# An audio tower on one core: the front's second bank, a third buffer of products, stores ahead of the experts' weights, and slots laid anew

## The chip, the cores and the metric

One NeuronCore of a Trainium2 chip runs the whole program in one launch. Its engines run side by side, each with its own queue in program order: TensorE (PE, matrix products into PSUM), VectorE (DVE), ScalarE (ACT), GpSimd (POOL, which does not reach PSUM) and SyncE (SP, which only issues transfers). They wait for each other through semaphores. PSUM has 8 banks. The metric is the device time of one execution in microseconds, the median of several.

## What is computed

`x` is 8 batches of 375 tokens with 64 features; the first layer leaves T = 371 tokens and 128 features. Five layers follow each other, the last four each with a layer norm ahead and a residual:

```
h = relu(window of 5 tokens @ W + b), normalised over all batches and tokens   # tok
h = h + mamba(ln(h))        # 256 inner features, 16 states, scan over tokens
h = h + moe_top2(ln(h))     # one choice of 2 of 8 experts for a batch, gelu, 512 hidden
h = h + attention(ln(h))    # one head; one row (the lowest of batch 0) is masked
h = h + moe_choice(ln(h))   # each of 8 experts takes its best 92 tokens, gelu, 256 hidden
# the scan of mamba, for each of 256 x 16:
h_t = exp(dt_t * A) * h_t-1 + dt_t * u_t * B_t ;  y_t = sum over states of h_t * C_t
```

## The kernel before

**Turns.** The program is a software pipeline over the 8 batches. Turn n (n = 0 to 9) has 32 slots. In turn n the scan of batch n runs (turns 0 to 7), with the front of batch n + 1 (its layer norm, convolution, gates and dt), the experts' layer of batch n - 1 and the attention layer of batch n - 2. In turns 8 and 9 no scan is left; the last layer, 64 parts (8 batches times 8 experts), begins there between the remaining steps and then runs alone.

**The scan.** A batch has 16 units of 2 states (the first 8 for the lower 128 features, the others for the upper) and 8 groups g of 2 units. For a group GpSimd makes the drives (`drive_group`, dt * u * B for 4 states, L696). For a unit u ScalarE writes two decays exp(dt * A) into a pair of PSUM banks (`decay_unit`, L835; two pairs in turn), VectorE scans them in place (`scan_unit`, L1082) and multiplies by C into the buffer `read` (`times_c`, L1064, the product). A decay of unit u waits for product u - 2. When both products of a group are there, GpSimd adds four states to one (`add_group`, L705 and L707, the pair sums) and TensorE sums the group into the y bank with an identity (`add_group`, L1391, sum g), group 0 and 4 behind a product with the skip weights D (L1389). `read` has two buffers: the product of an even unit waits until the sum of the group two before it has been read. After sums 3 and 7 VectorE multiplies by the gate (`gate`, L1070; gate 0 and gate 1, and the last is run in the next turn, so "gate' 1").

**PSUM.** Four banks are the two pairs of the scan; one is the y bank; `f_bank` holds the front and some of the experts' tiles; `a_bank` the experts' layer and the front's second halves: the upper half of the convolution (xi1) and of the z product (z1), each read by a silu; `p_bank` the attention layer.

**The order** on each engine is written out by hand: an engine's slot of the scan comes first, then each chain (attention, experts, front, and in turn 7 the choice of tokens) goes on until its next step's slot is later than this one. The tables FRONT_AT, EXPERTS_AT, ATTENTION_AT, with variants for the last turns (_END_, _LAST_), give each step its slot on all engines; DRIVE_AT and PAIRS_AT order GpSimd, SUM_AT TensorE's sums, GATED_AT the gates. PARTS8_AT and PARTS9_AT place the parts of the last layer in turns 8 and 9. A slot isn't a time: an engine that waits holds all that stands behind it.

**The chains' steps** that are spoken of below. Front: mean, var, norm, xi0, xi1 (L1350), silu, z0, z1 (L1355), silu_z (L798), bc and bc_copy, dt, dtu. Experts: out (L1417) and h1, mean, center, var, norm, gate and top (the choice of two), wcol, mix, up and gelu, down, add. Attention: q, k, v, three scores with their max and exp, scale, diag, three turns (L1502, transposing the probabilities) each copied by ScalarE (`turned`, L919), attn (L1508) and add (L1189), mean4, center4, var4, norm4, router, top4, exp4, prob4, gates. SyncE's queue stores rows of B and C of the next batch to memory (`store_b`), loads them spread over all partitions (`load_b`, `load_c`), and loads the two chosen experts' weights (`load_experts`, behind the wait for the choice).

**ScalarE's tables.** Gelu is in one table, ln and exp in another; a switch is an instruction of its own (ACT_TABLE_LOAD). Within the experts' layer the way back is issued by hand behind the fourth gelu.

**The last layer.** A part is up (6 passes, L1533), gelu (L950), the gate's product (L1256), rounding (L955), a split into two halves of precision (GpSimd, L750, or VectorE) and down three parts later.

## Time and profile before

| | |
|---|---|
| median of 3 runs | 807.53 us (807.11 to 813.64) |
| the profiled execution | 810.27 us, its span 808.5 us |
| busy: PE, DVE, ACT, POOL | 608.1, 578.0, 537.6, 475.8 us |
| granted TensorE clock, mean | 0.867 of full speed |
| first scan of turn 0; of turn 1 | 51.6; 101.1 us |
| first scan of turns 2, 3, 4 | 158.4, 225.0, 289.6 us |
| first scan of turns 5, 6, 7 | 353.8, 413.6, 477.6 us |
| last scan's end | 537.5 us |
| first gate's product of the last layer (part 0) | 568.8 us |
| the same of part 13, part 32 | 638.5, 721.6 us |

The profiled execution's span runs from its first to its last instruction. A clock of 1.00 is the level of 2.4 GHz, 0.5 that of 1.2 GHz; a mean between them says how long each was held. In a timeline a row has its start, its length, the engine, the line, what is written and read, how many instructions are merged, and in brackets how long the engine had been idle and what ended that.

### The profile page before, as it was taken

What the parts mean: (1) busy time and instruction counts of PE and PEld (TensorE: products, weight loads), DVE (VectorE), ACT (ScalarE), POOL (GpSimd) and SP (SyncE); (2) the same over time, 40 slices, a digit from 0 to 9 for tenths busy, and PEclk for the clock granted to TensorE, in tenths of its full rate; (3) what the DMA queues carried; (4) which work ended last, traced back from release to release, by engine and by line L of the source; (5) the groups of instructions that cost most, each with busy time, mean ns of one, the idle gap of its engine ahead of it and who ended that gap; (6) DMA issues with size and microseconds to landing.
All of it is one profiled execution on the core that took longest, in us unless ns stands there. A gap on an engine that the chain in (4) does not pass through costs nothing. (4 is left out here: it accounts for less than half of the span.)

```text
span 808.5 us, 7622 instructions
## 1 busy us (share of the span) xinstructions
PE 608.1 (75%) x2128; PEld 390.9 (48%) x2128; DVE 578.0 (71%) x990; ACT 537.6 (66%) x962; POOL 475.8 (59%) x338
## 2 busy tenths in 40 slices
PE   7646385787777877878778866866788776979998
PEld 4323142344444444444444433432565666878897
DVE  2348889788798689689889789992442455338986
ACT  2266366766867767767967765543866858586675
POOL 0069987967777857777877768624232333543333
PEclk9768577997998899899999797785889988989999
DMA  5062613503501620530630630130100000000000
GB/s 146 0 250 94 226 38 144 210 3 121 207 38 59 227 82 30 213 124 0 244 124 0 236 133 0 53 114 9 53 0 10 13 1 8 10 21 11 9 13 20
DMA packets 17608, 66.58 MB, mean 82 GB/s; under 512 B 2822, under 2 KB 6430, under 8 KB 17502
## 3 DMA queue, kind: packets, MB, share of 16 engines
q1 hardware_dynamic: 17278, 65.87, 23.1%
q8 instruction: 17, 0.28, 0.1%
q10 hardware_dynamic: 288, 0.23, 0.1%
q14 instruction: 25, 0.20, 0.1%
HBM read 62.38 MB, written 2.18 MB: 80 GB/s over the span
## 5 line engine op out<-in xcount | busy, mean ns | idle before, releaser
L1082 DVE TENSOR_TENSOR_SCAN psum<-psum,scan_area 128x371 f32<-128x371 f32 x256 | 223.8, 919 | 42.0 <-POOL scan_area L684 19.4
L696 POOL TENSOR_TENSOR scan_area<-carried,b_area 128x1484 f32<-128x1484 f32 x63 | 193.3, 3072 | 58.0 <-DVE psum L1082 57.8
L835 ACT ACTIVATE psum<-carried,neg_a 128x371 f32<-128x371 f32 x256 | 135.0, 564 | 59.0 <-DVE scan_area L1064 58.7
L1064 DVE TENSOR_TENSOR scan_area<-psum,c_area 128x742 f32<-128x742 f32 x128 | 118.5, 926 | 21.4 <-PE psum L1391 19.8
L705 POOL TENSOR_TENSOR scan_area<-scan_area 128x742 f32<-128x742 f32 x64 | 96.1, 1502 | 52.9 <-DVE scan_area L1064 52.9
L1256 DVE TENSOR_TENSOR hid_g<-hid,psum 128x742 f32<-128x742 f32 x64 | 59.3, 927 | 87.6 <-ACT hid L950 50.4
L1533 PE MATMUL psum<-x_parts,weights_hi 128*128 128x372 f32 x256 | 88.6, 382 | 7.2 <-ACT gates_hl L938 4.3
L950 ACT ACTIVATE hid<-psum,vecs 128x371 f32<-128x371 f32 x128 | 66.1, 568 | 39.1 <-PE psum L1533 38.7
L1391 PE MATMUL psum<-scan_area,ident 128*128 128x371 f32 x128 | 61.5, 567 | 25.1 <-POOL scan_area L707 25.0
L1443 PE MATMUL psum<-xn,expert 128*128 128x371 f32 x128 | 55.5, 536 | 25.9 <-ACT hid L879 11.5
L707 POOL TENSOR_TENSOR scan_area<-scan_area 128x371 f32<-128x371 f32 x64 | 62.3, 973 | 5.0
L750 POOL TENSOR_TENSOR hid_low_own<-hid_g,hid_hi 128x371 fp32r<-128x371 f32 x32 | 28.9, 926 | 53.5 <-ACT hid_hi L955 53.5
L1533 PEld LDWEIGHTS psum<-x_parts,weights_hi 128*128 128x128 f32 x256 | 51.6, 206 | 14.0 <-DVE hid_g L1256 4.4
L955 ACT ACTIVATE hid_hi<-hid_g 128x742 fp32r<-128x742 f32 x64 | 52.7, 823 | 8.2 <-DVE hid_g L1256 8.2
L1350 PE MATMUL psum<-front_area,w_conv 128*128 128x371 f32 x128 | 48.4, 530 | 5.0 <-ACT front_area L786 5.0
L1391 PEld LDWEIGHTS psum<-scan_area,ident 128*128 128x128 f32 x128 | 27.7, 225 | 48.8 <-POOL scan_area L707 32.5
L1502 PE MATMUL psum<-diag,probs 128*128 128x128 f32 (+1 forms) x144 | 32.5, 384 | 23.4 <-ACT diag L914 14.0
L1450 PE MATMUL psum<-hid,expert 128*128 128x371 f32 x128 | 43.8, 484 | 5.8 <-ACT hid L879 5.7
L879 ACT ACTIVATE hid<-psum,expert 128x371 f32<-128x371 f32 x64 | 35.1, 570 | 19.4 <-PE psum L1443 18.6
L1443 PEld LDWEIGHTS psum<-xn,expert 128*128 128x128 f32 x128 | 23.2, 202 | 49.1 <-ACT hid L879 23.1
L1533 PE MATMUL psum<-hid_hi,weights_hi 128*128 128x372 f32 x128 | 44.9, 350 | 1.1 <-DVE hid_low_own L1269 0.8
L1533 PE MATMUL psum<-x_parts,weights_low 128*128 128x372 f32 x128 | 45.2, 353 | 0.0
(225 smaller groups left out, 1247.9 us busy)
## 6 DMA issues: line engine op xcount, KB each, us to landing
b_area<-b_dram SPq DMA_DIRECT2D x32, 742.0 KB, 5.7
c_area<-c_dram SPq DMA_DIRECT2D x32, 742.0 KB, 4.4
expert<-moe SPq DMA_DIRECT2D x16, 514.5 KB, 4.0
weights_raw<-moe_w SPq DMA_DIRECT2D x4, 512.0 KB, 5.8
x_area<-xn SPq DMA_DIRECT2D x8, 185.5 KB, 6.0
out<-out_sb SPq DMA_DIRECT2D x8, 185.5 KB, 1.9
x_area<-x_t SPq DMA_DIRECT2D x1, 562.5 KB, 6.1
x_area<-x_t SPq DMA_DIRECT2D x1, 561.0 KB, 8.2
```

Of the source, the lines that this page charges most:

```text
L696: pool.tensor_tensor(drive[g % 2], dtu[i][:, half:half + 1, :].to_broadcast([P, GROUP, T]), b_rows[:, GROUP * states:GROUP * (states + 1), ...
L705: pool.tensor_tensor(r[:, 0:2, :], r[:, 0:2, :], r[:, 2:4, :], ALU.add).then_inc(pairs_added.sem, 1)
L707: pool.tensor_tensor(r[:, 0, :], r[:, 0, :], r[:, 1, :], ALU.add).then_inc(pairs_added.sem, 1)
L835: act.activation(ring[u % 2][:, k, 0:T], dt[i][:, half, :], ACT.Exp, scale=neg_a[:, at:at + 1])\
L950: ins = act.activation(hid1[e % 2][:, f, :], banks[:, f, 0:T], ACT.Gelu, bias=vec(k))
L955: act.activation(hid1_hi[e % HID].bitcast(F32R), hid1_g[e % 2], ACT.Copy)\
L1064: dve.tensor_tensor(read[u // 2 % 2][:, UNIT * (u % 2):UNIT * (u % 2 + 1), :], ring[u % 2][:, :, 0:T], c_rows[:, UNIT * states:UNIT * (sta ...
L1082: ins = dve.tensor_tensor_scan(h, h, drive[u // 2 % 2][:, UNIT * (u % 2) + k, :], 0.0, ALU.mult, ALU.add)
L1256: dve.tensor_tensor(hid1_g[e % 2], hid1[e % 2], gate_rows[:, 0:T].unsqueeze(1).to_broadcast([P, 2, T]), ALU.mult)\
L1391: mm(y_bank[:, 0:T], ident[:, :], read[g % 2][:, 0, :], start=False, stop=last)\
L1443: mm(place[:, 0:T], w[:, W1_AT + P * m:W1_AT + P * (m + 1)], xn2[:, :], start=True, stop=True).then_inc(a_mm.sem, 1)
L1533: ins = mm(out, w.bitcast(F32R), x.bitcast(F32R), start=(start and k == 0), stop=(stop and k == 2))
```

## The change

- The front's second halves (xi1, z1) are written to the y bank instead of `a_bank`, and read there. xi1 waits for gate' 1 of the batch two back, which is the last reader of that bank; the first sum of a batch (half 0) waits until ScalarE has read z1 of the next batch. `out` of the experts, which used to wait for that, doesn't any more.
- `read` has three buffers; group g of batch b takes buffer (8 b + g) mod 3, so the product of an even unit waits for the sum of the group three before it. The third buffer takes 5.9 KB a partition; what lies behind it in memory moves.
- `store_b` of the next batch stands ahead of `load_experts` on SyncE's queue; the two choices are now read from memory one by one, each ahead of its own transfer.
- All tables of slots are new.

```diff
+        READS = 3
-        scan_area = first_sb("scan_area", [P, 4, GROUP * T])
+        scan_area = first_sb("scan_area", [P, 2 + READS, GROUP * T])
-        read = [by_state(scan_area[:, 2 + i, :]) for i in range(2)]
+        read = [by_state(scan_area[:, 2 + i, :]) for i in range(READS)]
...
-        sb("to_c_area", [P, 352])
+        sb("to_c_area", [P, 352 + (READS - 2) * GROUP * T])
...
-        read_summed = signal("read_summed", NG, head=2)
+        read_summed = signal("read_summed", NG, head=READS)
...
-        SUM_AT = (10, 17, 20, 23, 28, 29, 35, 38)
+        SUM_AT = (13, 16, 18, 25, 27, 30, 37, 37)
-        SUM_END_AT = (10, 17, 20, 23, 28, 29, 30, 32)
+        SUM_END_AT = (14, 14, 23, 23, 26, 31, 35, 35)
...
+        def read_of(b, g):
+            return read[(NG * b + g) % READS]
...
-                chosen = [sp.value_load(top_i[0:1, j:j + 1], min_val=0, max_val=E - 1) for j in range(2)]
-                sp.sem_clear(experts_known)
-                for j, e in enumerate(chosen):
+                for j in range(2):
+                    e = sp.value_load(top_i[0:1, j:j + 1], min_val=0, max_val=E - 1)
+                    if j == 0:
+                        sp.sem_clear(experts_known)
...
             for n in range(2, B - 1):
+                store_b(n + 1, 1 - n % 2)
                 load_experts(n - 1)
                 loads(n + 1, 1 - n % 2, lambda: keep_rest(n - 2))
...
-                    act.activation(zs[i][:, half, :], (f_bank, a_bank)[half][:, 0:T], ACT.Silu).then_inc(f_read.sem, 1)
+                    act.activation(zs[i][:, half, :], (f_bank, y_bank)[half][:, 0:T], ACT.Silu).then_inc(f_read.sem, 1)
...
-                    wait(dve, read_summed, b, u // 2 - 1)
+                    wait(dve, read_summed, b, u // 2 + 1 - READS)
...
-                if b >= 3:
-                    wait(pe, a_read[0], b - 2, 0)
-                conv(1, a_bank[:, 0:T])
+                if b >= 2:
+                    wait(pe, y_gated_ready, b - 2, 2)
+                conv(1, y_bank[:, 0:T])
...
-                gates(1, a_bank[:, 0:T])
+                gates(1, y_bank[:, 0:T])
...
                     wait(pe, y_gated_ready, b, half)
+                    if half == 0 and b + 1 < B:
+                        wait(pe, f_read, b + 1, F_Z + 2)
...
                 yield places["out"]
                 wait(pe, y_gated_ready, b, 2)
-                if b + 2 < B:
-                    wait(pe, f_read, b + 2, F_Z + 2)
```

Three places in the order. First TensorE in turn 4, from k (`qkv_sb`, 128x371) to bc (`w_bc`); `w_conv` is xi0 and xi1, `diag_d` with the `ident` behind it is sum 0, `w_in_sb` z0 and z1, `w_out_sb` the experts' out, `k_t,q_t` a score. Before:

```order
L1474 MATMUL psum<-xn,qkv_sb 128x371
L1350 MATMUL psum<-front_area,w_conv 128x371 x4
L1478 MATMUL psum<-qkv_sb,xn 128x128 x3
L1350 MATMUL psum<-front_area,w_conv 128x371 x4
L1389 MATMUL psum<-carried,diag_d 128x371
L1391 MATMUL psum<-scan_area,ident 128x371
L1355 MATMUL psum<-front_area,w_in_sb 128x371 x2
L1494 MATMUL psum<-k_t,q_t 128x371
L1417 MATMUL psum<-y_gated,w_out_sb 128x371 x2
L1422 MATMUL psum<-h,mean_mat 128x371
L1375 MATMUL psum<-carried,w_bc 128x371 x2
```

And of the change, with its own line numbers:

```order
L1482 MATMUL psum<-xn,qkv_sb 128x371
L1358 MATMUL psum<-front_area,w_conv 128x371 x8
L1486 MATMUL psum<-qkv_sb,xn 128x128 x3
L1425 MATMUL psum<-y_gated,w_out_sb 128x371 x2
L1363 MATMUL psum<-front_area,w_in_sb 128x371 x2
L1502 MATMUL psum<-k_t,q_t 128x371
L1430 MATMUL psum<-h,mean_mat 128x371
L1399 MATMUL psum<-carried,diag_d 128x371
L1401 MATMUL psum<-scan_area,ident 128x371
L1383 MATMUL psum<-carried,w_bc 128x371 x2
```

Sum 0 went from ahead of the z pair to behind it, the first score and the experts' mean; out came ahead of the z pair.

Second VectorE at the end of turn 4, from scan 14 on (`psum<-psum,scan_area` is a scan, `scan_area<-psum,c_area` a product, `r_max` and `r_cent` are top4, `r_sum` to `r_prob` prob4, `h_1` the experts' second add). Before:

```order
L1082 SCALAR_TENSOR_TENSOR psum<-psum,scan_area 128x371 x2
L1064 TENSOR_TENSOR scan_area<-psum,c_area 128x742
L1082 SCALAR_TENSOR_TENSOR psum<-psum,scan_area 128x371 x2
L1203 TENSOR_REDUCE r_max<-psum 128x3
L1205 TENSOR_TENSOR r_cent<-psum,r_max 128x24
L1209 TENSOR_REDUCE r_sum<-psum 128x3
L1211 RECIPROCAL r_inv<-r_sum 128x3
L1213 TENSOR_TENSOR r_prob<-psum,r_inv 128x24
L1139 SCALAR_TENSOR_TENSOR h_1<-psum,w_col,h_1 128x371
L1064 TENSOR_TENSOR scan_area<-psum,c_area 128x742
```

And of the change:

```order
L1090 SCALAR_TENSOR_TENSOR psum<-psum,scan_area 128x371 x2
L1211 TENSOR_REDUCE r_max<-psum 128x3
L1213 TENSOR_TENSOR r_cent<-psum,r_max 128x24
L1072 TENSOR_TENSOR scan_area<-psum,c_area 128x742
L1090 SCALAR_TENSOR_TENSOR psum<-psum,scan_area 128x371 x2
L1217 TENSOR_REDUCE r_sum<-psum 128x3
L1219 RECIPROCAL r_inv<-r_sum 128x3
L1221 TENSOR_TENSOR r_prob<-psum,r_inv 128x24
L1147 SCALAR_TENSOR_TENSOR h_1<-psum,w_col,h_1 128x371
L1072 TENSOR_TENSOR scan_area<-psum,c_area 128x742
```

The two operations of top4 went from behind scan 15 to ahead of product 14.

Third ScalarE in turn 8, where the last layer begins (`gates_hl` is the typing of the gates, `probs` an exp of the attention, `e_square` the experts' square, `psum<-psum,eps_col` and `psum<-psum` their ln and exp, `hid<-psum,vecs` the gelus of a part, two each). Before:

```order
L938 ACTIVATE gates_hl<-gates_raw 16x1484
L909 ACTIVATE probs,s_sum<-psum,s_bias 128x371
L942 ACTIVATE x_parts<-x_area 128x371
L950 ACT_TABLE_LOAD
L950 ACTIVATE hid<-psum,vecs 128x371 x2
L850 ACTIVATE e_square<-e_centered 128x371
L854 ACT_TABLE_LOAD
L854 ACTIVATE psum<-psum,eps_col 128x371
L856 ACT_TABLE_LOAD
L856 ACTIVATE psum<-psum 128x371
L909 ACTIVATE probs,s_sum<-psum,s_bias 128x371
L950 ACT_TABLE_LOAD
```

And of the change:

```order
L946 ACTIVATE gates_hl<-gates_raw 16x1484
L858 ACTIVATE e_square<-e_centered 128x371
L917 ACTIVATE probs,s_sum<-psum,s_bias 128x371
L862 ACTIVATE psum<-psum,eps_col 128x371
L864 ACTIVATE psum<-psum 128x371
L917 ACTIVATE probs,s_sum<-psum,s_bias 128x371
L950 ACTIVATE x_parts<-x_area 128x371
L958 ACT_TABLE_LOAD
L958 ACTIVATE hid<-psum,vecs 128x371 x4
```

The square, ln, exp and the second exp of the attention went from behind the first part's gelus to ahead of them, and three table loads are gone there.

## Rows read from the trace of the kernel before

**Rows 1.** Stretches: us, then each engine's busy us (instructions), granted clock, DMA
```profile
51.50:101.10 49.60, 24.07 (x48) 10.89 (x48) 43.11 (x51) 26.24 (x47) 47.46 (x28) 0.64 0.54 198
...
289.60:353.80 64.20, 50.90 (x154) 28.04 (x153) 52.48 (x90) 47.27 (x90) 47.02 (x27) 0.89 0.33 116
353.80:413.60 59.80, 45.46 (x156) 24.97 (x155) 52.35 (x90) 47.26 (x90) 47.75 (x27) 1.00 0.34 124
...
568.80:638.50 69.70, 55.55 (x247) 43.74 (x247) 24.36 (x50) 52.86 (x84) 22.11 (x25) 0.92 0.07 22
638.50:721.60 83.10, 63.02 (x298) 54.92 (x297) 42.19 (x83) 60.33 (x96) 34.15 (x38) 0.89 0.02 7
721.60:808.50 86.90, 80.15 (x434) 73.06 (x433) 71.83 (x112) 58.83 (x100) 31.69 (x34) 0.99 0.04 15
```

**Rows 2.** The page's costliest groups: busy us, mean ns | idle before, releaser
```profile
L1064 DVE TENSOR_TENSOR scan_area<-psum,c_area 128x742 f32<-128x742 f32 x128 | 118.5, 926 | 21.4 <-PE psum L1391 19.8
...
L1391 PE MATMUL psum<-scan_area,ident 128*128 128x371 f32 x128 | 61.5, 567 | 25.1 <-POOL scan_area L707 25.0
```

**Rows 3.** Timeline of VectorE (DVE), turn 4, second half
```profile
329.20 0.54 DVE L1189 TENSOR_TENSOR tok_y<-h,psum 128x371 f32<-128x371 f32 x1 [2.78 <-PE psum L1508]
330.51 0.93 DVE L1064 TENSOR_TENSOR scan_area<-psum,c_area 128x742 f32<-128x742 f32 x1 [0.76 <-PE psum L1391]
...
340.27 1.76 DVE L1082 TENSOR_TENSOR_SCAN psum<-psum,scan_area 128x371 f32<-128x371 f32 x2 [2.31 <-ACT psum L835]
...
348.71 0.93 DVE L1064 TENSOR_TENSOR scan_area<-psum,c_area 128x742 f32<-128x742 f32 x1 [3.23 <-PE psum L1391]
349.60 1.76 DVE L1082 TENSOR_TENSOR_SCAN psum<-psum,scan_area 128x371 f32<-128x371 f32 x2
...
351.91 0.18 DVE L1209 TENSOR_REDUCE r_sum<-psum 128x3 f32<-128x24 f32 x1 [0.26 <-ACT psum L923]
```

**Rows 4.** Timeline of ScalarE (ACT), turn 4: the decays
```profile
339.60 2.06 ACT L835 ACTIVATE psum<-carried,neg_a 128x371 f32<-128x371 f32 x4
...
348.93 2.06 ACT L835 ACTIVATE psum<-carried,neg_a 128x371 f32<-128x371 f32 x4
```

**Rows 5.** Turn 4: ScalarE reads the z pair; TensorE's attention product
```profile
306.35 1.11 ACT L798 ACTIVATE carried<-psum 128x371 f32<-128x371 f32 x2 [0.52 <-PE psum L1355]
...
325.09 4.08 PE L1508 MATMUL psum<-probs_t,v_sb 128*128 128x371 f32 x6 [0.58 <-ACT probs_t L919]
```

**Rows 6.** Turn 1: two rows of VectorE, one of ScalarE
```profile
117.14 0.93 DVE L1064 TENSOR_TENSOR scan_area<-psum,c_area 128x742 f32<-128x742 f32 x1 [1.86 <-PE psum L1391]
...
122.44 0.93 DVE L1082 TENSOR_TENSOR_SCAN psum<-psum,scan_area 128x371 f32<-128x371 f32 x1
...
120.08 1.07 ACT L835 ACTIVATE psum<-carried,neg_a 128x371 f32<-128x371 f32 x2
```

**Rows 7.** Turn 7: rows of GpSimd (POOL), TensorE (PE) and VectorE
```profile
504.83 1.50 POOL L705 TENSOR_TENSOR scan_area<-scan_area 128x742 f32<-128x742 f32 x1
506.41 0.97 POOL L707 TENSOR_TENSOR scan_area<-scan_area 128x371 f32<-128x371 f32 x1
...
505.00 1.65 PE L1502 MATMUL psum<-diag,probs 128*128 128x128 f32 x6 [1.95 <-ACT diag L914]
507.23 1.65 PE L1502 MATMUL psum<-diag,probs 128*128 128x128 f32 x6 [0.58 <-ACT probs_t L919]
...
515.78 0.54 DVE L1189 TENSOR_TENSOR tok_y<-h,psum 128x371 f32<-128x371 f32 x1
```

**Rows 8.** Groups of ScalarE from 565 us on
```profile
L950 ACT ACT_TABLE_LOAD x12 | 15.4, 1283 | 0.2
...
L854 ACT ACT_TABLE_LOAD x1 | 1.3, 1283 | 0.0
```

**Rows 9.** Chain of waits in the end: start us, us, what
```profile
573.55 1.28 ACT L950
...
574.85 1.03 ACT hid L950 x2
```

More of the change, by code:

```diff
@@ L358, in audio_tower @@
-        EXPERTS_AT = dict(out=12, h1=10, mean=9, center=11, square=11, var=17, rs=13, norm=14, gate=21, top=15,
-                          exp=15, pair=18, wcol=23, weigh=21, mix=23, up0=(9, 28, 0, 13), gelu0=(8, 11, 0, 10),
-                          down0=7, add0=26, up1=(18, 11, 9, 14), gelu1=(26, 16, 10, 16), down1=29, add1=30)
-        ATTENTION_AT = dict(mean3=5, center3=0, square3=0, var3=2, rs3=1, norm3=2, q=6, q_copy=2, k=6, k_copy=5, v=7,
-                            v_copy=8, low=9, lowest=0, score=(12, 16, 19), top=(10, 12, 14), exp=(10, 13, 14),
-                            scale=15, diag=12, turn=(22, 0, 2), turned=(9, 17, 18), attn=9, add=20, mean4=23,
-                            center4=21, square4=23, var4=28, rs4=26, norm4=27, router=29, top4=30, exp4=30, prob4=0,
-                            gates=31, gates_copy=14)
@@ L366, in audio_tower @@
-        EXPERTS_END_AT = dict(out=10, h1=10, mean=11, center=11, square=12, var=13, rs=11, norm=14, gate=15, top=15,
-                              exp=16, pair=16, wcol=17, weigh=18, mix=20, up0=(20, 21, 22, 23),
-                              gelu0=(20, 21, 22, 23), down0=18, add0=25, up1=(25, 26, 27, 28), gelu1=(25, 26, 27, 28),
-                              down1=29, add1=30)
-        ATTENTION_END_AT = dict(mean3=2, center3=1, square3=2, var3=3, rs3=4, norm3=5, q=6, q_copy=6, k=7, k_copy=7,
-                                v=8, v_copy=9, low=10, lowest=9, score=(10, 12, 14), top=(10, 12, 14),
-                                exp=(11, 13, 15), scale=16, diag=16, turn=(17, 18, 19), turned=(17, 18, 19), attn=20,
-                                add=20, mean4=21, center4=21, square4=22, var4=23, rs4=24, norm4=25, router=28,
-                                top4=28, exp4=29, prob4=29, gates=30, gates_copy=30)
@@ L375, in audio_tower @@
-        ATTENTION_LAST_AT = dict(mean3=0, center3=1, square3=2, var3=3, rs3=4, norm3=5, q=6, q_copy=6, k=7, k_copy=7,
-                                 v=8, v_copy=9, low=9, lowest=9, score=(10, 12, 14), top=(10, 12, 14),
-                                 exp=(11, 13, 15), scale=16, diag=16, turn=(17, 18, 19), turned=(17, 18, 19), attn=20,
-                                 add=20, mean4=21, center4=21, square4=22, var4=23, rs4=24, norm4=25, router=28,
-                                 top4=28, exp4=29, prob4=29, gates=30, gates_copy=30)
@@ new lines, in audio_tower @@
+        ATTENTION_AT = dict(mean3=0, center3=0, square3=0, var3=3, rs3=1, norm3=2, q=8, q_copy=2, k=8, k_copy=7, v=11,
+                            v_copy=8, low=11, lowest=8, score=(12, 15, 17), top=(10, 12, 14), exp=(11, 13, 15),
+                            scale=15, diag=15, turn=(23, 23, 23), turned=(17, 17, 18), attn=23, add=20, mean4=23,
+                            center4=21, square4=22, var4=24, rs4=27, norm4=27, router=29, top4=28, exp4=31, prob4=30,
+                            gates=30, gates_copy=31)
@@ new lines, in audio_tower @@
+        EXPERTS_END_AT = dict(out=6, h1=8, mean=7, center=10, square=11, var=12, rs=12, norm=14, gate=17, top=14,
+                              exp=18, pair=18, wcol=20, weigh=18, mix=20, up0=(20, 21, 23, 23),
+                              gelu0=(20, 21, 21, 22), down0=24, add0=24, up1=(25, 26, 26, 27), gelu1=(25, 26, 26, 27),
+                              down1=28, add1=31)
+        ATTENTION_END_AT = dict(mean3=2, center3=6, square3=9, var3=4, rs3=9, norm3=7, q=7, q_copy=9, k=8, k_copy=9,
+                                v=11, v_copy=10, low=9, lowest=6, score=(11, 11, 13), top=(12, 12, 14),
+                                exp=(12, 13, 16), scale=15, diag=17, turn=(18, 18, 19), turned=(18, 18, 19), attn=21,
+                                add=24, mean4=23, center4=24, square4=22, var4=24, rs4=24, norm4=26, router=28,
+                                top4=29, exp4=31, prob4=31, gates=30, gates_copy=31)
@@ new lines, in audio_tower @@
+        ATTENTION_LAST_AT = dict(mean3=0, center3=0, square3=2, var3=3, rs3=4, norm3=4, q=6, q_copy=5, k=7, k_copy=5,
+                                 v=8, v_copy=6, low=17, lowest=17, score=(9, 11, 16), top=(9, 11, 14),
+                                 exp=(10, 14, 14), scale=14, diag=14, turn=(17, 18, 20), turned=(17, 18, 18), attn=20,
+                                 add=19, mean4=20, center4=19, square4=19, var4=22, rs4=22, norm4=25, router=29,
+                                 top4=25, exp4=30, prob4=28, gates=31, gates_copy=31)
@@ L560, in loads @@
             def loads(n, i, before_last):
-                store_b(n, i)
                 for g in range(GROUPS):
```

36 lines of the change are left out of this document (21 added, 15 removed).

## Prediction

> **What bounds the kernel now.** I read the table of stretches first, one row for each turn of the scan and for three pieces of the end [rows 1], then the timelines of VectorE, ScalarE, TensorE and GpSimd inside single turns. Turns 2 to 6 all look like turn 4, so one of them, times five, carries that part. In turn 4 VectorE is busy 52.48 of 64.20 us: no engine is full, VectorE comes nearest, and its waits are the time to be had. Turn 0 is different: GpSimd is busy 47.46 of 49.60 us. The end has two regimes: 568.8 to 721.6, where 32 of the 64 parts of the last layer run between the steps of the last two batches (no engine over 80% busy), and 721.6 to 808.5, where the other 32 run nearly alone and TensorE is busy 80.15 of 86.90 us. The change doesn't touch the last.
>
> The waits of turn 4 [rows 3]: 2.78 us for the attention product of TensorE, 0.76 us for group sum 3, 2.31 us for decay 13, 3.23 us for group sum 5, 0.26 us for exp4. The two on sums are what a third buffer of products acts on: over the run 19.8 us of VectorE's waits before products end on a sum [rows 2].
>
> **The y bank and the third buffer (first half of a turn).** The second half of the next batch's silu pair now goes through the y bank, so group 0 of a batch, which also lives there, starts only when that bank has been read. In turn 4 the read ends at 306.35 + 1.11 = 307.46 [rows 5]; the sum can only follow that. With two buffers product 4 would wait for it; with three, product 6 does, two units later (64.2/16 = 4 us each). Cost 0, gain the small wait of product 4. That wait is largest in turn 1, 1.86 us [rows 6]. Without it and with `out` moved ahead of the z pair, scan 6 can start when decay 6 is there, 120.08 + about 0.6 = 120.7, not at 122.44: at most 1.7 us, I take **1.6** and 0.2 for the turn's end, -1.8. In turn 4 the same gain is about 0.4 us and is lost at once: the chain scale, diag, three turns, attention product starts 0.4 us earlier, but decay 9 and the gate's exp now stand ahead of the first copy `turned` on ScalarE. So the 2.78 us stay.
>
> **Second half of a turn.** Behind the attention product at 329.2 [rows 5] product 10 no longer waits (0.76), mean4 stands ahead of sum 3, and gate 0 is moved behind scan 12. VectorE would be a microsecond ahead. But ScalarE sets the pace: between decay 12, which waits for product 10, and decay 13 at 339.60 stand a square, the mix, a table load, four gelus and another load [rows 4]; nothing in that chain gets shorter. It starts 0.65 to 0.76 us earlier, and 0.65 is what arrives. The 3.23 us on sum 5 are nearly worth nothing: product 14 will need only sum 4 and run at 345.5, but scan 15 needs decay 15, on ScalarE at 348.93 behind four more gelus and two loads; its first half lands at 349.5, and scan 15 starts at 349.60 today [rows 3]. Gain 0.1. At the turn's end the first two router operations move into that wait and exp4's 0.26 goes: from scan 15's end, 351.36, to the third operation, 351.91, that is 0.55, of which I take 0.35. Sum 0.65 + 0.1 + 0.35 = **1.1 us a turn, times five -5.5**. Bounds: 0, if the chain on ScalarE swallows all, and 9.1 a turn (2.78 + 0.76 + 2.31 + 3.23), if every wait went.
>
> The Trainium skill ("Perfetto Trace Analysis", section on optimization strategy) says that a gap that repeats on the engine that should be saturated can mean too few buffers for the next tile. The 0.76 and 3.23 us are such gaps; by that rule the third buffer gives back 4.0 us in such a turn, by the rows of ScalarE 0.8.
>
> **Turn 0**: GpSimd is full, the order drive 7 before dtu only moves its wait: -0.5 (bounds 0 and -2.1, its idle time [rows 1]).
>
> **Turn 7** gets worse. SUM_END_AT puts sums 2 and 3 at 23, which on TensorE is ahead of the three turns; sum 3 needs the pair sums of group 3, on GpSimd now behind drive 5, at 504.83 to 507.38 [rows 7]. The first turn runs at 505.00 today. It will run after the sum (two passes of 0.57 us [rows 2]), at about 508.5, 3.5 us later. VectorE reaches the add without a wait today (515.78); one more round of the choice (1.2 us) and gate 0 (0.5 us) now stand ahead of it, which leaves about 1.8 us of new wait, less 0.3 carried from its first half: **+1.5**. Bounds 0 and +3.5.
>
> **The end.** On ScalarE, laying the steps of the two chains together saves switches between the gelu table and the ln/exp table: in the program's order 28 loads become 21, counted from that of the first part. Before, after the first part come two loads for ln and exp and one back to gelu; now ln and exp of the variance stand ahead of the first gelu. A load is 1.283 us [rows 8], and such loads stand in the chain of waits [rows 9]: 7 x 1.283 = 9.0 us of ScalarE, of 113 us it is busy in 152.8 [rows 1]. Not all lie on the path, and some steps now stand back to back with no part between to cover the trip from engine to engine. I take 0.6 of them, **-5.3**. gate' 1 of batch 7 comes 0.5 us later (behind two fewer rounds but a later product 15), hidden behind the attention chain, which starts as before. Bounds: -12 and +17 (below).
>
> The Trainium skill ("ScalarE: Activation LUTs", on what a table load costs) adds to the 1.28 us a drain that brings a switch to 2.66 us; by that estimate seven loads are 18.6 us and the end's term -11. In the rows of this trace the next activation starts 0.02 us behind the load (573.55 + 1.28, then 574.85), so the sum goes by 1.283.
>
> **The experts' weights**: rows of B and C go to memory ahead of the wait for the chosen experts on SyncE's queue. No wait of VectorE in turn 4 ends on a transfer [rows 3]: 0. If cover were gone it would be the two stores, under 1 us.
>
> **Sum**: -1.8 - 5.5 - 0.5 + 1.5 - 5.3 = -11.6 us. The profiled execution took 810.27 us (span 808.5): 798.7. The median of the runs is 807.53, 2.7 lower; the same sum from there gives 795.9. I predict **796**.
>
> **Rivals.**
> A. ScalarE eats the turns too: the 0.65 and 0.35 don't arrive, and the loads saved were covered. What speaks for it: both late waits of a turn end on ScalarE already. Left are turn 1, turn 0 and a part of the end, against turn 7: about -2, **805**.
> B. The clock. Turn 5 is 59.80 us at clock 1.00, turn 4 64.20 at 0.89 [rows 1]: in turn 4 the attention product ran at 1.2 GHz, 4.08 us, after a stretch in which TensorE had little work between the turns, in turn 5 at 2.4. If the new order keeps the high level in the three more of turns 2, 3, 4 and 6: 796 - 3.5 x 4.4 = **781**. Against it: the gaps ahead of the turns stay. It can go the other way for turn 5, +4.4, still within 801.
> C. The buffer rule in full: all 19.8 us [rows 2] less about 3 counted above come back: 796 - 17 = **779**. Against it: decay 15.
> D. Slower: bare steps. In turns 8 and 9 `turned` 1 and 2, exp 1 and 2, add and center4, norm4 and top4 are laid back to back, some nine places. A bare trip TensorE, ScalarE, TensorE is from 505.00 to 507.23, 2.2 us [rows 7]. Nine make 20 us; if only 3 us of loads pay for it, the end is +17, with the scan's -6 in all +11: **818**. It decides against the change from about seven bare trips on the path (6 + 9 = 15 us).
> That the change does nothing is not likely to be seen; it would be A.
>
> **Chances.** Forecast 0.44 (790 to 802), A 0.22, B 0.10, C 0.09, D 0.15. About 1% (8 us) is what a measurement can tell from no change. Under 799.5: 0.37 of the forecast's 0.44, B and C: 0.56. Over 815.6: D, 0.15. Within: 0.29. The range reaches down to C and up past A to 811, which leaves out most of D and little else.
>
> **What would show it.** Right: product 14 starts without a wait in turns 2 to 6 and scan 15 waits some 3 us for decay 15; turn 4 near 63 us at the same clock; the add of turn 7 waits 2 us; 21 loads from the first part on, and 568.8 to 721.6, 152.8 us, shorter by 5. Wrong: turns at clock 1.00 (B); scan 15 without a wait (C); parts of turn 9 farther apart than today's 83.1/19 = 4.4 us with TensorE waiting for `turned` or exp (D).

## The result, and the profile after

The changed kernel takes **773.46 us** (median of 4 runs, 772.8 to 776.67); the kernel before took 808.4 us beside it. The ratio is 0.957, with an interval of 0.952 to 0.962. The forecast was 796 us, range 779 to 811. The direction was right; the size was not. The time fell by 4.3%, three times the forecast, and lies below the range.

These are the stretches of the changed kernel, as in [rows 1]: turns 0, 4, 5, 6 and 7, then from the last scan to the first part of the last layer, and the three pieces of the end. Behind the length of a stretch stand the busy times of TensorE's matmuls, its weight loads, VectorE, ScalarE and GpSimd, then the granted clock and the DMA's share and rate.

```profile
51.20:98.30 47.10, 24.51 (x48) 10.99 (x48) 43.06 (x52) 26.96 (x49) 45.18 (x26) 0.64 0.56 208
280.60:342.70 62.10, 51.28 (x154) 28.78 (x154) 52.09 (x90) 47.08 (x90) 47.04 (x27) 0.86 0.36 120
342.70:403.70 61.00, 48.99 (x155) 27.57 (x155) 51.97 (x90) 47.07 (x90) 47.76 (x27) 0.92 0.36 122
403.70:465.70 62.00, 50.86 (x154) 28.46 (x152) 52.05 (x90) 47.13 (x90) 46.64 (x27) 0.86 0.33 119
465.70:531.90 66.20, 46.59 (x116) 24.83 (x116) 59.97 (x113) 35.76 (x70) 39.30 (x23) 0.74 0.18 59
531.90:558.10 26.20, 18.77 (x50) 10.33 (x49) 12.08 (x28) 9.74 (x18) 11.11 (x21) 0.75 0.06 19
558.10:616.10 58.00, 51.50 (x239) 40.45 (x238) 23.56 (x50) 43.93 (x75) 21.59 (x24) 0.96 0.08 26
616.10:686.40 70.30, 61.34 (x311) 53.20 (x310) 40.92 (x83) 57.77 (x94) 34.33 (x38) 0.95 0.03 8
686.40:771.00 84.60, 77.47 (x423) 70.69 (x421) 70.74 (x112) 58.45 (x100) 31.64 (x34) 1.00 0.05 15
```

And these two are of the kernel before, its turn 7 and what follows up to the first part:

```profile
477.60:537.50 59.90, 42.88 (x118) 22.77 (x118) 57.91 (x105) 35.64 (x69) 38.67 (x23) 0.80 0.20 69
537.50:568.80 31.30, 18.80 (x36) 9.23 (x36) 13.51 (x35) 7.87 (x15) 10.65 (x21) 0.53 0.03 9
```

Set beside each other (the start of each turn's first scan bounds a turn; parts 0 to 31 are mixed with the last batches, 32 to 63 run alone):

| stretch | before, us | after, us | difference | forecast |
|---|---|---|---|---|
| turn 0 | 49.5 | 47.1 | -2.4 | -0.5 |
| turn 1 | 57.3 | 56.3 | -1.0 | -1.8 |
| turns 2 to 6 | 319.1 | 311.0 | -8.1 | -5.5 |
| turn 7 | 59.9 | 66.2 | +6.3 | +1.5 |
| last scan to part 0 | 31.3 | 26.2 | -5.1 | 0 |
| parts 0 to 12 (turn 8) | 69.7 | 58.0 | -11.7 | -5.3 for both |
| parts 13 to 31 (turn 9) | 83.1 | 70.3 | -12.8 | |
| parts 32 to 63 | 86.9 | 84.6 | -2.3 | 0 |

From the start to the last scan's end 5.6 us are saved, where 6.3 were forecast. That this total fits is luck: turn 7 is 4.8 us worse than forecast, turns 2 to 6 are 2.6 us better and turn 0 is 1.9 us better. The end is 31.9 us shorter where 5.3 were forecast. Some 2 us of that have only moved: VectorE is busy 57.91 us in turn 7 before and 59.97 after, the two rounds of the choice that now run ahead of the last scan.

The page's costliest groups, which answer to [rows 2]; the third is the gate product of the last layer's parts, all 64 of them:

```profile
L1072 DVE TENSOR_TENSOR scan_area<-psum,c_area 128x742 f32<-128x742 f32 x128 | 118.2, 923 | 1.9
L1401 PE MATMUL psum<-scan_area,ident 128*128 128x371 f32 x128 | 56.5, 535 | 15.6 <-POOL scan_area L715 15.6
L1264 DVE TENSOR_TENSOR hid_g<-hid,psum 128x742 f32<-128x742 f32 x64 | 59.3, 926 | 52.6 <-ACT hid L958 28.2
```

The last of these was, in the kernel before:

```profile
L1256 DVE TENSOR_TENSOR hid_g<-hid,psum 128x742 f32<-128x742 f32 x64 | 59.3, 927 | 87.6 <-ACT hid L950 50.4
```

Of the 87.6 us before, 12.0 stand at parts 32 to 63; of the 52.6 after, 10.8. The products of the scan no longer wait (1.9 us of idle time against 21.4). VectorE in turn 4 shows where that went, as [rows 3] did for before:

```profile
318.75 0.54 DVE L1197 TENSOR_TENSOR tok_y<-h,psum 128x371 f32<-128x371 f32 x1 [2.95 <-PE psum L1516]
...
321.06 0.54 DVE L1202 TENSOR_TENSOR a_centered<-tok_y,psum 128x371 f32<-128x371 f32 x1 [0.93 <-PE psum L1520]
...
326.98 0.54 DVE L1078 TENSOR_TENSOR y_gated<-carried,psum 128x371 f32<-128x371 f32 x1 [1.01 <-PE psum L1401]
...
330.78 1.76 DVE L1090 TENSOR_TENSOR_SCAN psum<-psum,scan_area 128x371 f32<-128x371 f32 x2 [2.42 <-ACT psum L843]
...
337.17 0.18 DVE L1211 TENSOR_REDUCE r_max<-psum 128x3 f32<-128x24 f32 x1 [1.19 <-PE psum L1528]
...
339.16 1.76 DVE L1090 TENSOR_TENSOR_SCAN psum<-psum,scan_area 128x371 f32<-128x371 f32 x2 [0.75 <-ACT psum L843]
```

The add still waits 2.95 us and decay 13 still costs 2.42. The 3.23 us on sum 5 are gone, and 1.19 us on the router's product and 0.75 us on decay 15 stand in their place. Decay 15 is on ScalarE at 338.49, so scan 15 starts with it, as the forecast said.

### The profile page after: what moved, and what is told of

Same layout as the page of the kernel before. It is cut to its first block and busy times, and to the rows that moved or that the text cites. A ratio compares the mean times of both kernels' runs of the same rounds, so it can differ in the third digit from the quotient of the medians.

```text
span 771.0 us, 7624 instructions
## 1 busy us (share of the span) xinstructions
PE 603.5 (78%) x2128; PEld 388.8 (50%) x2128; DVE 573.2 (74%) x990; ACT 526.5 (68%) x955; POOL 475.8 (62%) x338
## 5 line engine op out<-in xcount | busy, mean ns | idle before, releaser
L1264 DVE TENSOR_TENSOR hid_g<-hid,psum 128x742 f32<-128x742 f32 x64 | 59.3, 926 | 52.6 <-ACT hid L958 28.2
L1541 PE MATMUL psum<-x_parts,weights_hi 128*128 128x372 f32 x256 | 84.7, 366 | 6.1 <-ACT hid L958 2.0
L1401 PE MATMUL psum<-scan_area,ident 128*128 128x371 f32 x128 | 56.5, 535 | 15.6 <-POOL scan_area L715 15.6
L1541 PEld LDWEIGHTS psum<-x_parts,weights_hi 128*128 128x128 f32 x256 | 49.2, 196 | 13.3 <-DVE hid_g L1264 5.0
L1458 PE MATMUL psum<-hid,expert 128*128 128x371 f32 x128 | 45.7, 500 | 6.9 <-ACT hid L887 6.8
L1401 PEld LDWEIGHTS psum<-scan_area,ident 128*128 128x128 f32 x128 | 26.2, 213 | 36.9 <-POOL scan_area L715 22.2
L1451 PEld LDWEIGHTS psum<-xn,expert 128*128 128x128 f32 x128 | 25.5, 214 | 37.9 <-ACT hid L887 18.7
```

The source lines that it names most:

```text
L1264: dve.tensor_tensor(hid1_g[e % 2], hid1[e % 2], gate_rows[:, 0:T].unsqueeze(1).to_broadcast([P, 2, T]), ALU.mult)\
L1401: mm(y_bank[:, 0:T], ident[:, :], read_of(b, g)[:, 0, :], start=False, stop=last)\
L1451: mm(place[:, 0:T], w[:, W1_AT + P * m:W1_AT + P * (m + 1)], xn2[:, :], start=True, stop=True).then_inc(a_mm.sem, 1)
L1541: ins = mm(out, w.bitcast(F32R), x.bitcast(F32R), start=(start and k == 0), stop=(stop and k == 2))
```

## Experiments

All numbers below are medians of 4 timed runs (10 for the third buffer), with the ratio to the kernel before measured beside it. Medians of the kernel before scatter from 808 to 813 between sets; runs of one variant of after lie within 5.5 us of one another, so I compare their medians with the 773.46 us of after, and don't read anything into 1 or 2 us. Slot tables are numbers that set where in a turn a step stands on its engine's queue.

**1. Is it the end or the turns?** Edit: in the kernel after, the six tables of the end as before.

```diff
...
-        PARTS8_AT = (9, 13, 13, 15, 17, 17, 18, 20, 20, 24, 25, 25, 26, 31)
-        PARTS9_AT = (0, 2, 4, 6, 8, 8, 10, 12, 12, 12, 15, 16, 17, 18, 20, 22, 24, 24, 26, 30)
+        PARTS8_AT = (9, 11, 13, 14, 15, 16, 18, 19, 20, 22, 24, 26, 28, 30)
+        PARTS9_AT = (0, 1, 5, 7, 8, 10, 11, 12, 13, 14, 16, 17, 18, 19, 21, 22, 23, 25, 26, 29)
...
```

(The other four are EXPERTS_END_AT, ATTENTION_END_AT, ATTENTION_LAST_AT and SECOND_CHOICE_AT.)

> The changed kernel with the six tables of the end (EXPERTS_END, ATTENTION_END, ATTENTION_LAST, PARTS8, PARTS9, SECOND_CHOICE) put back to those of before. Theory 1, the layout of the end carries the gain (the profiled span from the last scan's end on went from 271.0 to 239.1 us, the scan part only by 5.6): about 800 us, ratio 0.99, and the end near 270 us. Theory 2, the end is shorter because of what came before it (y bank, third buffer, turn 7): ratio stays near 0.96, end near 240 us.

Measured: 800.49 us, ratio 0.988 (0.982 to 0.994). The other way round, the kernel before with only these six as after:

> The kernel before with only these six tables of the end new. Theory 1: about 780 us, ratio 0.965, the end near 242 us. Theory 2: no change, ratio 1.0. If both this and the run with the end's tables put back show a part of it, the two parts depend on each other.

Measured: 782.92 us, ratio 0.963 (0.957 to 0.970). The six tables are worth 27 us from either side, and the rest of the change 9 us. This is the term that the forecast put at 5.3.

**2. Which turn of the end?** Turn 8's three tables as before (PARTS8_AT, EXPERTS_END_AT, ATTENTION_END_AT), then turn 9's other three:

```diff
...
-        SECOND_CHOICE_AT = (0, 3, 4, 4, 4, 7, 9, 10, 19, 19, 21, 21, 21)
+        SECOND_CHOICE_AT = (2, 3, 4, 5, 6, 7, 8, 9, 10, 11, 15, 13, 14)
...
```

> The changed kernel with the tables of turn 8 alone put back (EXPERTS_END, ATTENTION_END, PARTS8). Theory 1a, table loads of ScalarE (five of the seven saved are in turn 8, 1.28 us each): 6 us slower than the changed kernel, about 780. Theory 1b, how steps and parts interleave, so that the whole trip between engines counts: 12 us or more slower, about 788.

> The changed kernel with the tables of turn 9 alone put back (ATTENTION_LAST, PARTS9, SECOND_CHOICE). Theory 1a, table loads (two): 2.6 us slower, about 776. Theory 1b, interleaving: 10 us or more slower, about 785. My own rival of bare steps (turn 9 laid worse): faster than the changed kernel.

Measured: 785.71 us (0.969, 0.964 to 0.974), +12 us, and 786.83 us (0.969, 0.964 to 0.974), +13 us. The two add up to 25.6 of the 27. The program has 66 loads of ScalarE's tables after; with turn 8's old tables it has 71, with turn 9's 68, before 73.

**3. What a load costs on this path.** Eight loads are added in turn 8, between the two GELUs of a part:

```diff
                     ins = act.activation(hid1[e % 2][:, f, :], banks[:, f, 0:T], ACT.Gelu, bias=vec(k))
+                    if f == 0 and b * E + e in (2, 5, 8, 11):
+                        act.preload_act_table_set(LN_EXP)
```

> The kernel after with eight table loads of ScalarE added in turn 8: in each of the last layer's parts 2, 5, 8 and 11 the other function table is loaded between the two GELUs, and GELU's is loaded again (66 loads become 74). Theory 1a (ScalarE's loads lie on the path there; they are what the new turn 8 saves): 8 x 1.283 = 10.3 us, so about 783.5 us, and the first 13 parts take 68 us instead of 58.0. Theory 1b (what counts there is the order of matmuls and gates; the loads are mostly hidden): under 4 us, at most 777 us.

Measured: 784.74 us (0.968, 0.961 to 0.974), +11.3 us or 1.41 us a load; the first 13 parts take 69.0 us instead of 58.0. The timeline of ScalarE at one of these parts shows two of them:

```profile
581.88 0.57 ACT L958 ACTIVATE hid<-psum,vecs 128x371 f32<-128x371 f32 x1
582.45 1.28 ACT L960 ACT_TABLE_LOAD   x1
583.74 1.28 ACT L958 ACT_TABLE_LOAD   x1
585.03 0.57 ACT L958 ACTIVATE hid<-psum,vecs 128x371 f32<-128x371 f32 x1
```

The next activation starts 0.01 us behind the load, and the program pays all of the 1.283 us; the runs can't tell 1.41 from that. Nothing covers ScalarE at these four parts. If a load saved elsewhere were worth as much as one added here, the five of turn 8 would be 7 of its 12 us, and the two of turn 9 would be 3 of its 13. That is an estimate: the saved loads stood at other places, and the next experiment loses nearly as much without a load more. By the page "ScalarE: Activation LUTs" of the Trainium skill (section on what a table load costs, 2.66 us with the drain) eight loads are 21 us by estimate; the measurement decides for 11.3.

**4. Turn 8's batch steps or its parts?** Only the tables of the last batches' own steps as before, the parts' places as after (66 loads):

```diff
-        EXPERTS_END_AT = dict(out=6, h1=8, mean=7, center=10, square=11, var=12, rs=12, norm=14, gate=17, top=14,
+        EXPERTS_END_AT = dict(out=10, h1=10, mean=11, center=11, square=12, var=13, rs=11, norm=14, gate=15, top=15,
...
```

> The kernel after with turn 8's two tables for the last batches' own work (experts of batch 7, attention of batch 6) as before, and the parts' places and all else as after; 66 loads as in after. If the places of the parts carry turn 8's 12 us (with the five loads they save), this one stays within 3 us of after, 771 to 776 us. If the batches' own steps carry them, it is near the 785.7 us of the kernel with all three tables old.

Measured: 784.32 us (0.968, 0.961 to 0.974), +10.9 us without one load more. With the parts' places old too, and five loads more, it was +12.2. So the old steps cost most of turn 8's 12 us beside the new places of the parts, and the five loads hardly show on top of that (1.4 us). The parts' places of turn 8 were not put back alone, so how the 12 us split is not shown. In the profiled execution the first part comes 30.3 us behind the last scan instead of 26.2, and parts 0 to 12 take 65.8 us instead of 58.0. VectorE's gate products wait for TensorE from 558 to 616 us, 18.9 us in 5 times (6.8 in 3 in the kernel after):

```profile
DVE hid_g L1264 <- PE psum L1557: 18.9, 5, 8.4
```

**5. Turn 9's tables one by one**: only the parts' places as before, only the last attention's, only the second choice's. The PARTS9_AT and SECOND_CHOICE_AT lines are those of the diffs above. Of attention's table the first line is:

```diff
-        ATTENTION_LAST_AT = dict(mean3=0, center3=0, square3=2, var3=3, rs3=4, norm3=4, q=6, q_copy=5, k=7, k_copy=5,
+        ATTENTION_LAST_AT = dict(mean3=0, center3=1, square3=2, var3=3, rs3=4, norm3=5, q=6, q_copy=6, k=7, k_copy=7,
...
```

> The kernel after with only turn 9's places of the parts as before (66 loads). Turn 9's three tables together are worth 13 us. If the parts' places carry them, 784 to 787 us; if attention's or the choice's steps do, 771 to 777 us.

> The kernel after with only turn 9's table of the last attention as before (66 loads). It moves low (the small half of the chunk sums) ahead again, from slot 17 to 9, and holds add, mean4 and var4 back by a slot or two. If attention's steps carry turn 9's 13 us, 784 to 787 us; if the parts' places do, 771 to 777 us; a third each if it is the three together, about 777 us.

> The kernel after with only turn 9's places of the second choice as before. With the parts' places alone or attention's alone as before the time rose by 19.6 and 20.4 us, more than the 13.4 us of the three together, so turn 9's tables fit one another and each in the wrong company stalls the queues. The choice runs on VectorE alone, and nothing but its own last step is waited for early in turn 9: if that reading holds, this one costs under 4 us, 773 to 777 us. If the choice's rounds too hold back the attention's and the parts' steps behind them on VectorE, 780 us or more.

Measured: 793.08 us (0.978, 0.972 to 0.985), 793.91 us (0.979, 0.972 to 0.985) and 779.35 us (0.961, 0.955 to 0.967): +19.6, +20.4 and +5.9 us, where all three together are +13.4. All three fell outside the ranges that were expected, the third by under 1 us. The tables have no prices that add up; each fits the others of its set. The waits of TensorE in turn 9 with only the attention's table old show what happens in a mixed company:

```profile
PE psum L1479 <- DVE xn L1158: 8.0, 1, 8.0
```

and the timeline of VectorE beside it, in the same kernel:

```profile
623.19 0.93 DVE L1264 TENSOR_TENSOR hid_g<-hid,psum 128x742 f32<-128x742 f32 x1 [1.50 <-ACT hid L958]
...
629.93 0.93 DVE L1264 TENSOR_TENSOR hid_g<-hid,psum 128x742 f32<-128x742 f32 x1 [4.73 <-ACT hid L958]
...
634.37 0.54 DVE L1158 TENSOR_TENSOR xn<-a_centered,psum 128x371 f32<-128x371 f32 x1
```

VectorE stands 4.73 us at the gate product of a part, then runs three rounds of the choice; the normalized tokens (L1158) that the q product of TensorE waits for are queued behind them, and behind the q product stand all matmuls of the next parts.

**6. One number.** In that kernel `norm3` goes from slot 5 to 4, ahead of that gate product:

```diff
-        ATTENTION_LAST_AT = dict(mean3=0, center3=1, square3=2, var3=3, rs3=4, norm3=5, q=6, q_copy=6, k=7, k_copy=7,
+        ATTENTION_LAST_AT = dict(mean3=0, center3=1, square3=2, var3=3, rs3=4, norm3=4, q=6, q_copy=6, k=7, k_copy=7,
```

> The kernel after with turn 9's table of the last attention as before but for one number: norm3 at slot 4, as after, where the table of before has 5 (793.9 us with 5). With 5, TensorE waits 8.0 us at the q product for VectorE's normalized tokens (L1158), ScalarE then 6.1 us for q, and parts 13 to 32 take 88.6 us instead of 70.3. If it is the place of this one step behind a part's gate product on VectorE that stalls both queues, the 8.0 us go and at least as much of the time: at most 786 us. If the table as a whole is what is late, it stays above 790 us.

Measured: 785.22 us (0.969, 0.963 to 0.976), 8.7 us back. VectorE's row is now

```profile
624.81 0.54 DVE L1158 TENSOR_TENSOR xn<-a_centered,psum 128x371 f32<-128x371 f32 x1 [2.41 <-ACT psum L902]
```

Then the same number set back to 5 in the kernel after, and set to 4 in the kernel with all three old tables:

> The kernel after with one number changed the other way: norm3 of turn 9 at slot 5, as before, where after has 4. On VectorE this puts a part's gate product and three rounds of the choice ahead of the normalized tokens, on which the q product of TensorE waits. If that place is what counts whatever the rest of the table is, +8 to +10 us: 781 to 784 us. If it only counts in the company of the other old numbers, 773 to 777 us.

> The kernel after with turn 9's three tables as before but norm3 at slot 4 instead of 5. In this company the number moves the normalized tokens ahead of one round of the choice only (1.2 us), and no part's gate product stands between: 0 to -1.5 us against the 786.8 us with 5, 785 to 787 us. If early normalized tokens are worth 8 us by themselves, 778 to 780 us.

Measured: 779.91 us (0.961, 0.955 to 0.968), +6.4 us, between the two ranges expected, and 786.59 us (0.970, 0.964 to 0.976), no change. In the first of the two TensorE waits 9.09 us at q, where it waits 2.33 in the kernel after:

```profile
629.03 1.65 PE L1479 MATMUL psum<-xn,qkv_sb 128*128 128x384 f32 x2 [9.09 <-DVE xn L1158]
```

The number is worth 6.4 to 8.7 us where a part's gate product and three rounds of the choice stand at that place, and nothing that can be told where one round does.

**7. The third buffer alone**, on the kernel before:

```diff
-        read = [by_state(scan_area[:, 2 + i, :]) for i in range(2)]
+        read = [by_state(scan_area[:, 2 + i, :]) for i in range(3)]
-                    wait(dve, read_summed, b, u // 2 - 1)
+                    wait(dve, read_summed, b, u // 2 - 2)
```

> The kernel before with a third buffer of products and nothing else changed; before is 808 us. My reading: the wait at product 14 (0.8 us a turn, 21.4 us over the run in all products) goes, but scan 15 then waits for its decay instead; 0 to -3 us, 805 to 808 us. The rule of too few buffers: all waits of the products go, -8 to -20 us, 788 to 800 us.

Measured: 809.43 us, ratio 1.000 (0.996 to 1.003). The page's groups of this run, product and scan (before: the product idles 21.4 us, the scan 42.0):

```profile
L1069 DVE TENSOR_TENSOR scan_area<-psum,c_area 128x742 f32<-128x742 f32 x128 | 118.4, 925 | 2.1
L1087 DVE TENSOR_TENSOR_SCAN psum<-psum,scan_area 128x371 f32<-128x371 f32 x256 | 223.9, 919 | 53.5 <-ACT psum L840 33.0
```

and turn 4 of it, product 14 and scan 15:

```profile
346.17 0.93 DVE L1069 TENSOR_TENSOR scan_area<-psum,c_area 128x742 f32<-128x742 f32 x1
350.06 1.76 DVE L1087 TENSOR_TENSOR_SCAN psum<-psum,scan_area 128x371 f32<-128x371 f32 x2 [2.97 <-ACT psum L840]
```

The wait of 3.23 us at product 14 becomes one of 2.97 us at scan 15. The rule of the Trainium skill ("Perfetto Trace Analysis", optimization strategy) that a repeated gap on the engine that should be saturated can mean too few buffers pointed at the right buffer, and its removal was worth nothing here: over the run the products' idle time fell by 19.3 us and the scans' rose by 11.5. One place differs: turn 0 fell from 49.5 to 47.3 us, and turn 1 rose from 57.3 to 59.5. The clock is a rival that this run doesn't exclude for the rest. The ten runs had a mean granted clock of 0.849 to 0.862, those of the kernel before in the same set 0.861 to 0.875, and turn 5 took 63.1 us at 0.92 where it had taken 59.8 at 1.00. So the buffer may have given back a few microseconds that a lower clock took. The profiled execution is also one of the two longest of the ten (814.0 us).

**8. Bank and buffer without the turns' slots.** The end's tables are as after; all tables of the turns as before, but for sum 0, which the bank forbids ahead of slot 13:

```diff
-        SUM_AT = (13, 16, 18, 25, 27, 30, 37, 37)
+        SUM_AT = (13, 17, 20, 23, 28, 29, 35, 38)
```

> The y bank for the front's second half, the third buffer, the stores ahead and the six tables of the end are as after; the slots of the turns (all twelve tables) are as before, but that sum 0 stands at slot 13 instead of 10, since the bank asks for it. The end's tables alone on the kernel before gave 782.9 us, all of after 773.5. Theory T1 (the turns' 9 us are the slots', laid for the new bank): 781 to 786 us or more. Theory T2 (they come with the bank and the buffer): 773 to 776 us.

Measured: 784.32 us (0.967, 0.960 to 0.974). With the end's tables alone it was 782.92. Bank and buffer by themselves bring nothing that can be told; the turns' 9 us come with the slots (eleven tables). Whether these slots would bring it without bank and buffer was not tried. Turn 4 takes 64.5 us in it.

**9. Turn 7's tables as before** (pair adds, sums, gates of y, first choice) in the kernel after:

```diff
...
-        SUM_END_AT = (14, 14, 23, 23, 26, 31, 35, 35)
+        SUM_END_AT = (10, 17, 20, 23, 28, 29, 30, 32)
...
```

> The kernel after with turn 7's four tables (pair adds, sums, gates of y, first choice) as before. In after turn 7 takes 66.2 us from its first to its last scan's start, 6.3 more than before; about 2.4 us of these are two rounds of the choice that now stand ahead of the last scan, about 1.8 us the add that waits for sum 3. Theory A (these four tables are a cost, the end doesn't need them): the last scan starts 4 us earlier and the end keeps most of it, 769 to 771 us. Theory B (what leaves turn 7 comes back in turn 8, where the choice and the last gate then stand): within 1.5 us of 773.5. Theory C (turn 8's tables were laid for this turn 7, and stall with another one, as turn 9's did one by one): over 776 us.

Measured: 779.97 us (0.961, 0.956 to 0.967), +6.5 us; turn 7 takes 70.9 us. TensorE, then VectorE:

```profile
494.67 1.60 PE L1401 MATMUL psum<-scan_area,ident 128*128 128x371 f32 x2 [6.61 <-POOL scan_area L715]
496.21 0.20 PE L1437 MATMUL psum<-gate_w_sb,pooled 128*1 128x8 f32 x2
```

```profile
496.44 0.15 DVE L1118 SCALAR_TENSOR_TENSOR gate_row<-psum,gate_b_sb 1x8 f32<-1x8 f32 x1 [5.27 <-PE psum L1437]
```

A group sum waits 6.61 us for GpSimd's pair add, the experts' gate of 0.2 us stands behind it, and VectorE with all its scans waits for that gate. Turn 7 with the same four tables takes 59.5 us in the kernel of experiment 8, where the steady slots are old too. So turn 7 gets longer by the new steady slots (59.5 to 70.9 us with its own tables old), and its own new tables take 4.7 us of that back. On balance they are not the cost that I had made of them. But the wait that I had named is there: in the kernel after, TensorE waits for the pair sums of group 3 ahead of the first turn of the probabilities.

```profile
496.04 1.60 PE L1401 MATMUL psum<-scan_area,ident 128*128 128x371 f32 x2 [2.84 <-POOL scan_area L715]
497.44 1.49 PE L1510 MATMUL psum<-diag,probs 128*128 128x128 f32 x6
```

VectorE then waits for the attention product at the add:

```profile
507.89 0.54 DVE L1197 TENSOR_TENSOR tok_y<-h,psum 128x371 f32<-128x371 f32 x1 [3.27 <-PE psum L1516]
```

**10. Stores behind the experts' weights** again:

```diff
-            store_b(2, 0)
             load_experts(0)
+            store_b(2, 0)
```

> The kernel after with the stores of B's and C's rows issued behind the loads of the experts' weights again (and the two index reads ahead of both loads), as before. Forecast 0: the rows are stored with tens of microseconds to spare, 772.5 to 774.5 us. Rival: the load of B's rows becomes late and the first scan of a turn waits, 2 us or more for each of turns 2 to 6, over 783 us.

Measured: 774.91 us (0.954, 0.948 to 0.960): no difference that can be told.

**11. The add's wait.** Three slots, then one:

```diff
-                          exp=16, pair=18, wcol=23, weigh=21, mix=23, up0=(23, 23, 26, 26), gelu0=(23, 23, 23, 23),
+                          exp=16, pair=18, wcol=23, weigh=23, mix=23, up0=(23, 23, 26, 26), gelu0=(23, 23, 23, 23),
...
-                            scale=15, diag=15, turn=(23, 23, 23), turned=(17, 17, 18), attn=23, add=20, mean4=23,
-                            center4=21, square4=22, var4=24, rs4=27, norm4=27, router=29, top4=28, exp4=31, prob4=30,
+                            scale=15, diag=15, turn=(23, 23, 23), turned=(17, 17, 18), attn=23, add=22, mean4=23,
+                            center4=23, square4=22, var4=24, rs4=27, norm4=27, router=29, top4=28, exp4=31, prob4=30,
```

> The kernel after with three slots of the steady turn changed on VectorE: attention's add from 20 to 22 (behind scan 11), its center4 from 21 to 23, the experts' weigh from 21 to 23. In turn 4 of after the add waits 2.95 us for the attention product and center4 0.93 us. If VectorE is the bound there and its own work fills the wait, 1 to 3 us in each of turns 2 to 7, 757 to 768 us. If what then comes later (the second mean, the router, whose product r_max already waits for 1.2 us) gives it back, 772 to 775 us; if TensorE and ScalarE, which stand behind the mean, hold back scan 13, over 775 us.

Measured: 777.01 us (0.959, 0.953 to 0.966), +3.6 us and no gain. The add doesn't wait any more in turn 4, and three others wait longer in its place:

```profile
320.87 1.76 DVE L1090 TENSOR_TENSOR_SCAN psum<-psum,scan_area 128x371 f32<-128x371 f32 x2 [1.72 <-ACT psum L843]
322.54 0.53 DVE L1197 TENSOR_TENSOR tok_y<-h,psum 128x371 f32<-128x371 f32 x1
...
329.16 0.54 DVE L1078 TENSOR_TENSOR y_gated<-carried,psum 128x371 f32<-128x371 f32 x1 [2.76 <-PE psum L1401]
```

Only the add behind product 10 (`add=21`):

> The kernel after with one number changed: attention's add from slot 20 to 21, behind product 10 instead of ahead of it. The product takes 0.93 us and its input is there, so the add's wait shrinks by 0.9 us and nothing else is later: -0.9 us in each of six turns, 768 us. If the sum of the pairs or ScalarE takes it, 772 to 775 us.

Measured: 770.41 us (768.41 to 771.1), ratio 0.951 (0.944 to 0.958). The add waits 1.98 us instead of 2.95, center4 1.77 instead of 0.93; turn 4 is not shorter (62.8 us), turn 7 is (63.9 instead of 66.2), and there the add waits 0.96 us instead of 3.27. The result lies between the two that were expected. Its four runs lie below all four of after, in another set of runs; I take it as the fastest kernel here, by about 3 us. Why turn 7 gains and turn 4 doesn't is open.

## Why the prediction was wrong, step by step

- **The end, -5.3: this step failed.** The forecast costed it by one thing, the seven loads of ScalarE, times 0.6 for cover. (0.6 of 9.0 is 5.4, a slip of 0.1.) The count was right (28 to 21). The cover was mis-sized if the saved loads are priced like the added ones: at 1.41 us each, not 0.6 of 1.283, the term is about -10, an estimate. Even so 17 of the 27 us are left. The larger miss is what the step put at nothing, or counted only as a risk: the places of steps on in-order queues. Without one load more, old places cost 10.9 us in experiment 4 and 19.6 and 20.4 us in experiment 5, and one number alone cost 6.4 us in experiment 6. As the tables don't add up, how the 27 us split between loads and places is not shown.
- **Rival D (bare steps, 818)** looked at the same places and drew the opposite sign. The parts of turn 9 are 70.3/19 = 3.7 us apart, not farther than 4.4. The bare trip was 2.2 us in [rows 7]; a step queued behind a part's gate product made TensorE wait 8.0 and 9.09 us, with the matmuls of the next parts behind the one that waited, and cost the program 6.4 to 8.7 us. The forecast gave a price to the first only.
- **Last scan to part 0, 0**: -5.1. This comes with the tables of the turns, not with the six of the end: the stretch takes 26.6 us with the end's tables old and 30.7 with only these new. With turn 7's four tables as before it takes 29.0. About 2 us are choice rounds moved into turn 7; which steps make up the rest is open.
- **Parts 32 to 63, 0** ("the change doesn't touch the last"): -2.3. It goes with turn 9's tables: with these old the stretch takes 86.5 us, with turn 8's old 84.7.
- **Turns 2 to 6, -5.5**: -8.1, the same sign, and the mechanism held at the point that it named: product 14 runs without a wait and scan 15 starts with decay 15. That the 2.78 us of the add stay was right too (2.95). In experiments 7 and 8 neither the buffer alone nor bank and buffer together changed the time, with the clock as a rival in both (0.873 to 0.875 in the runs of experiment 8, 0.878 to 0.888 with the end's tables alone). The size per turn differs from turn to turn (-1.2, -4.0, -2.1, +1.2, -2.0) with the granted clock: turn 5 ran at 1.00 before and 0.92 after.
- **Turn 0, -0.5**: -2.4, near the bound. The step was mis-sized: the third buffer alone gives 2.2 us there. **Turn 1, -1.8**: -1.0.
- **Turn 7, +1.5**: +6.3, of which 2 are the moved choice. The wait at the add came as described, but is 3.27 us, not 1.8, and one of 1.42 us at the router's product is not in the forecast. That the new tables of turn 7 are a cost on balance was wrong (experiment 9): setting them back costs 6.5 us more.
- **Stores 0**: holds. **Rival C** (the buffer rule, 779) falls with experiment 7, though its time came nearest: a rival's number can be near by another cause. **Rival A** falls with the result: turns 2 to 6 gained 8.1 us and the end 31.9, and the loads added in experiment 3 were not covered. **Rival B**, the clock: the turns did not stay at 1.00 (0.86, 0.92, 0.86).
- **The range** was made from the same terms as the sum. Its low end had the clock or the buffer rule in it, but no case in which laying the end's six tables anew removes waits there, though VectorE idled for 87.6 us ahead of the parts' gate products before, 75.7 of them at parts 0 to 31.

What stays open is the share of the clock in the end. The granted clock rose from 0.92 and 0.89 in turns 8 and 9 to 0.96 and 0.95. TensorE was busy 118.57 us there before and 112.84 after, for about the same number of matmuls, so by estimate the clock holds at most 5.7 of the 24.5 us. The same tables of turn 9 took 70.3 us at 0.95, 69.4 at 0.98 (experiment 2, turn 8 old) and 68.4 at 1.00 (experiment 4), which points to some 2 us for such a rise in turn 9. That it rose because TensorE stood still less is my reading and wasn't tried. Open too is which other places make up turn 9's 13 us.

## What to carry to other kernels

Where several chains of work share in-order queues, price a step's place by what is queued behind the engine that waits for it, not by the trip of the step alone; an edit that lays such an order anew in a stretch where a large group idles can give back a good part of that idle time, and the range should reach there. In this one case the group's idle time fell by 35.0 us, and the six tables gave 27 us. Tables that were laid together have no prices one by one: +20, +20 and +6 us alone were +13 together, so change them as a set, or search one number at a time by the wait that it causes. A buffer more at a step with a wait is worth at most what the next step's input allows: here 3.23 us of wait became 2.97 us one step later.

## What the runs showed of the hardware that I had not expected

A table load of ScalarE, added between the two gelus of a part, cost the whole program 1.41 us, as much as its own 1.283 us within the scatter of the runs, though in the kernel after the engine is busy for only 43.93 of 58.00 us in that stretch. Idle time of an engine on average was no cover for a load at a given place.
